# Gelu statistics by transposes and a VectorE sum, with the reciprocal rms and the input scaling moved, in a fused adaLN-attention-FFN kernel

**Trace summary.** One profiled execution on the slowest core, in us unless ns is written; L12 is line 12 of the kernel. 1 busy time (PEld: TensorE's weight loads), 2 busy tenths in 40 slices (PEclk: granted clock), 3 DMA queues, 4 the chain that ended last, 5 costly groups with the idle time before them and its releaser, 6 DMA issues.

```text
span 1106.9 us, 24395 instructions
## 1 busy us (share of the span) xinstructions
PE 1059.4 (96%) x9463; PEld 669.1 (60%) x9463; DVE 855.8 (77%) x1612; ACT 804.3 (73%) x1370; POOL 556.9 (50%) x367
## 2 busy tenths in 40 slices
PE   8668899999999999999999999999999999999898
PEld 2234566657666665766666566666666566666665
DVE  4777769787887968788786878778787877877656
ACT  4867686868778686877868586786858687684954
POOL 1852290836538092654819274471917446281613
PEclk9879999999999999999999999999999999999999
DMA  9910303131121313122131312103131311212100
GB/s 342 336 36 20 94 9 80 61 77 58 35 68 44 96 44 78 58 43 60 44 97 44 78 59 55 67 28 93 44 77 59 67 56 35 47 39 59 58 20 20
DMA packets 79522, 77.13 MB, mean 70 GB/s; under 512 B 8624, under 2 KB 59952, under 8 KB 78896
## 3 DMA queue, kind: packets, MB, share of 16 engines
q1 hardware_dynamic: 79376, 75.57, 24.3%
q10 hardware_dynamic: 32, 0.01, 0.0%
HBM read 41.85 MB, written 8.40 MB: 45 GB/s over the span
## 4 chain that ended last, share of the span: by engine, by line
PE 88%; DVE 4%; ACT 3%; issue 1%; POOL 1%; DMA 1%; SPq 1%; ACTq 0%; DVEq 0%
PE F L952 10%; PE F L953 10%; PE F L783 10%; PE F L785 9%; PE QB L714 4%; PE QB L715 3%; PE QA L714 3%; PE QB L716 3%; PE QA L715 3%; PE QA L716 3%; PE T L999 3%; PE SB L842 2%; PE SA L842 2%; PE PV L859 2%; PE PV L858 2%; PE PV L857 2%
## 5 line engine op out<-in xcount | busy, mean ns | idle before, releaser
L952 PE MATMUL F<-yT_hi,fc_t 128*128 128x256 f16 x1024 | 227.6, 274 | 0.0
L953 PE MATMUL F<-yT_lo,fc_t 128*128 128x256 f16 x1024 | 227.3, 274 | 0.0
L664 POOL TENSOR_TENSOR rqk<-ssq,half 128x16 f32<-128x16 f32 x64 | 193.4, 3028 | 48.0 <-DVE ssq L1481 48.0
L783 PE MATMUL F<-proj_t,hs 128*128 128x512 f16 x512 | 195.0, 381 | 0.0
L785 PE MATMUL F<-proj_t,hs 128*128 128x512 f16 x512 | 194.8, 380 | 0.0
L633 POOL TENSOR_TENSOR acc<-acc,hg 128x512 f32<-128x512 f32 x96 | 149.8, 1561 | 15.7 <-ACT hg L1118 2.8
L1442 DVE SCALAR_TENSOR_TENSOR hs<-hg,g_inv,hs 128x512 f16<-128x512 f32 x128 | 105.1, 821 | 63.8 <-ACT hs L1123 63.6
L633 POOL TENSOR_TENSOR acc<-hg 128x512 f32<-128x512 f32 x16 | 20.3, 1267 | 210.7 <-ACT hg L1118 197.7
L1118 ACT ACTIVATE hg<-F,g_fc 128x512 f32<-128x512 f32 x128 | 87.3, 682 | 47.1 <-PE F L953 47.1
L640 POOL TENSOR_TENSOR acc<-acc,hq 128x512 f32<-128x512 f32 x90 | 114.0, 1267 | 14.0 <-ACT hq L1189 5.8
L627 POOL TENSOR_TENSOR rs<-var,half 128x1 f32<-128x1 f32 x32 | 17.6, 550 | 201.6 <-DVE var L1310 201.6
(11 more groups left out here) (239 smaller groups left out, 2732.8 us busy)
## 6 DMA issues: line engine op xcount, KB each, us to landing
stk<-qkT SPq DMA_DIRECT2D x128, 128.0 KB, 2.4
xtok<-in_x SPq DMA_DIRECT2D x17, 512.0 KB, 3.9
xT_sb<-in_xT SPq DMA_DIRECT2D x16, 512.0 KB, 3.5
stk<-qkT SPq DMA_DIRECT2D x128, 64.0 KB, 2.1
xres<-in_x SPq DMA_DIRECT2D x15, 512.0 KB, 3.6
out<-xres SPq DMA_DIRECT2D x15, 512.0 KB, 2.8
stk<-in_w_emb SPq DMA_DIRECT2D x4, 512.0 KB, 7.0
fc_t<-in_w_qkv SPq DMA_DIRECT2D x2, 1024.0 KB, 11.2
```

The lines of the kernel that those rows point to most:

```text
L664: pool.tensor_tensor(rqk[:, n % 2, :], ssq[:, n % 2, :], half[:, :], ALU.pow).then_inc(rqk_r, 1)
L783: pe.matmul(FB[t][:, :], hs[:, 0, k // 2, col:col + P], proj_t[:, k, :], start=(k == 0), stop=False)
L952: pe.matmul(dst, w, yT_hi[:, k, :], start=(k == 0), stop=False)
L953: mm = pe.matmul(dst, w, yT_lo[:, k, :], start=False, stop=(k == KT - 1))
```

**Old kernel.**

| | before |
|---|---|
| median of 3 runs | 1107.61 us (1107.48 to 1108.66) |
| profiled execution, its own time | 1108.78 us |
| its span | 1106.9 us |
| TensorE (PE) busy | 1059.4 us, 96% |
| VectorE (DVE) busy | 855.8 us, 77% |
| ScalarE (ACT) busy | 804.3 us, 73% |
| GpSimd (POOL) busy | 556.9 us, 50% |
| VectorE idle before p_lo (L1459), for ScalarE's p_hi | 38.0 us (bank SA) and 27.9 us (bank SB) |
| waits of TensorE between 500 and 620 us | none |

**Computes.**

```python
xn  = rms_norm(x, g_norm) * (1 + scale(cond)) + shift(cond)
q, k, v = split_heads(xn @ W_qkv)                 # 16 heads of 32
attn = softmax(rms_norm(q) @ rms_norm(k).T * 32 ** -0.5)
o = attn @ v;  y = o + o @ W_out
h = gelu(layer_norm(y) @ ternary(w_fc).T)         # 2048 hidden
out = x + layer_norm(h) @ ternary(w_proj).T       # absmax_quant here only clips
```

**Patch.** The row sums of the folded gelu outputs and squares were matmuls with a column of ones, four float32 matmuls with one output column each. Now the four blocks are transposed into bank T, and VectorE sums them along the free axis and scales the sums in an instruction of its own. From iteration 1 on, GpSimd computes 1/rms (`rx`) at the start of the iteration, ahead of the gelu sums, and not in head 3; its way through DRAM to `rx_all` is issued around the row of maxima; and VectorE scales the input in heads 1 to 4, one piece in each, and not in heads 12 and 13. Iterations up to 0 keep their order.

```diff
+EARLY_RMS_AT = 3
-FOLD_AT, RMS_AT, RS2_AT, STAT_AT, OUT1_AT = 10, 3, 12, 14, 15
+FOLD_AT, SECOND_RMS_AT, RS2_AT, STAT_AT, OUT1_AT = 10, 3, 12, 14, 15
-SCALE_AT = {12: (0, 1), 13: (2, 3)}
+SCALE_AT, SECOND_SCALE_AT = {1: (0,), 2: (1,), 3: (2,), 4: (3,)}, {12: (0, 1), 13: (2, 3)}
 def rms_at(i):
-    return FIRST_RMS_AT if isinstance(i, int) and i == -1 else RMS_AT
+    return FIRST_RMS_AT if i == -1 else SECOND_RMS_AT if i == 0 else None
+def scale_at(i):
+    return SECOND_SCALE_AT if i == 0 else SCALE_AT
...
# sync engine
+            def store_rms(b):
+                sp.wait_ge(rx_r, nth(b, 1, 1))
+                sp.dma_start(rx_row, rx[:, :]).then_inc(ld_row, 16)
...
+                if pre is not None and not early(pre) and not held(pre) and not held(qkv):
+                    store_rms(pre)
                 if att is not None and not first(att):
                     maxima_row(i, att)
+                if pre is not None and not early(pre) and not held(pre) and not held(qkv):
+                    spread_rms(pre)
...
-                if pre is not None and not early(pre):
-                    sp.wait_ge(rx_r, nth(pre, 1, 1))
-                    sp.dma_start(rx_row, rx[:, :]).then_inc(ld_row, 16)
-                    if not held(pre):
-                        spread_rms(pre)
+                if held(pre) or held(qkv):
+                    store_rms(pre)
+                if held(qkv):
+                    spread_rms(pre)
...
# GpSimd
+                def rms(b):
+                    pool.wait_ge(msx_r, nth(b, 1, 1))
+                    pool.tensor_tensor(rx[:, :], msx[:, :], half[:, 0:TT], ALU.pow).then_inc(rx_r, 1)
...
+                if pre is not None and not early(pre) and rms_at(i) is None:
+                    rms(pre)
                 if ffn is not None:
...
-                    if h == rms_at(i) and pre is not None:
-                        pool.wait_ge(msx_r, nth(pre, 1, 1))
-                        pool.tensor_tensor(rx[:, :], msx[:, :], half[:, 0:TT], ALU.pow).then_inc(rx_r, 1)
+                    if pre is not None and (h == rms_at(i) or h == EARLY_RMS_AT and early(pre) and rms_at(i) is None):
+                        rms(pre)
...
# TensorE
                         for s in range(2):
                             for t in range(TT):
-                                mm = pe.matmul(T[:, s * TT + t:s * TT + t + 1], accf[:, s, t * P:(t + 1) * P],
-                                               ones[:, 0:1], start=True, stop=True)
+                                mm = pe.transpose(T[:, (s * TT + t) * P:(s * TT + t + 1) * P],
+                                                  accf[:, s, t * P:(t + 1) * P], ident[:, :])
...
# VectorE
-                        dve.tensor_scalar(st[:, :, :].rearrange("p s t -> p (s t)"), T[:, 0:2 * TT], 1.0 / F, None,
-                                          ALU.mult).then_inc(unturned, 1)
+                        dve.tensor_reduce(st_sum[:, :], T[:, :].rearrange("p (c n) -> p c n", n=P), AX, ALU.add
+                                          ).then_inc(unturned, 1)
                         dve.wait_ge(unturned, turn(i, ("stats", 0)) + 1)
+                        dve.tensor_scalar(st[:, :, :].rearrange("p s t -> p (s t)"), st_sum[:, :], 1.0 / F, None,
+                                          ALU.mult).then_inc(st_r, 1)
+                        dve.wait_ge(st_r, nth(ffn, 1, 1))
...
-                    if pre is not None and not early(pre) and not held(pre) and h in SCALE_AT:
-                        for k in SCALE_AT[h]:
+                    if pre is not None and not early(pre) and not held(pre) and h in scale_at(i):
+                        for k in scale_at(i)[h]:
                             scale_input(pre, k)
```

More of the change, by code:

```diff
@@ L303, in adaln_ffn_kernel @@
         st = sb("st", [P, 2, TT])
+        st_sum = sb("st_sum", [P, 2 * TT])
         st2 = sb("st2", [P, TT])
@@ L419, in adaln_ffn_kernel @@
         fold_r = sem("fold_r")
+        st_r = sem("st_r")
         st2_r = sem("st2_r")
```

**Outcome.** Run time stayed within half a per cent, down by 0.25%.

The changed kernel takes 1105.23 us (median of 16 runs, 1102.93 to 1106.81) against 1107.47 us for the kernel before (16 runs). The ratio is 0.9975 with a 95% interval of 0.9969 to 0.9982: a real gain of a quarter of a per cent, about 2.7 us by the ratio and 2.2 us by the two medians, where 4.8 us were forecast. The profiled execution has a span of 1103.4 us.

The account below looks back on a forecast made before the run. TensorE, busy for 96% of the span, was taken to bound the kernel. Savings of 14 x 0.31 + 0.42 = 4.8 us, with the moves off the path, gave 1102.8 us, range 1100.0 to 1105.6.

Parts of the forecast that it names:

- What the statistics save: TensorE, gelu statistics: four transposes replace eight one-column passes, 0.47 us for 0.89 us, saving 0.42 us in each of 16 statistics.
- The wait for bank T: Head 13: piece transposes wait until VectorE's sum has left bank T, so TensorE keeps 0.31 of 0.42 us in 14 iterations.
- the release: Between the end of VectorE's sum at 550.63 and the start of the piece transposes: bank T free at about 550.70.
- The last statistics: The one statistic without piece transposes behind it: TensorE keeps all of the 0.42 us.
- The moves, called off the path: Input scaling, four pieces of about 0.45 us in heads 1 to 4, and GpSimd's 0.69 us power do not move the end.
- the slack that was forecast: VectorE's wait for p_hi in heads 1 to 4, 66 us over the run; about 0.69 us at the first two head norms' transposes.
- The strongest way to the other side: GpSimd's delay reaches head 4's transposes, scaling delays p_lo, each 0.4 us per iteration: about 1111 us; slower by over 0.2%: 0.04.

**Why the direction was right and the size was not.**

The main cause of the measured gain is that the gelu statistics hold TensorE for 0.46 us in each iteration in place of 0.89 us, in a stream that has next to no holes to absorb it. More than half of that is lost again, because TensorE then waits in heads 13 and 15 for VectorE. The numbers that show both: with the sum over bank T issued ahead of the normalization of head 12, and nothing else changed, both waits were gone and the kernel took 0.9941 of the time of the kernel before (1100.53 us against 1108.14 us, about 6.5 us by the ratio), while the change as made is at 0.9975, about 2.7 us. Both times include the moves of 1/rms and of the input scaling, which alone are worth nothing.

The forecast of 1102.8 us was 2.4 us too low: the measured 1105.23 us lies only 0.4 us inside the upper end of the stated range.

- **What the statistics save.** The forecast was 0.89 - 0.47 = 0.42 us per iteration. Measured are 0.89 - 0.46 = 0.43 us. Right.
- **The wait for bank T.** The forecast said that the transposes of the fourth piece of q and k must wait until the new sum has left bank T, and that this takes back 0.11 us. The mechanism was right: the sum runs from 484.65 to 485.33 in the new trace, 0.68 us, at the very phase that was forecast. The term that was mis-sized is the release: 0.07 us were put between the end of the sum and the start of the transposes, a figure that rested on no row, and the trace shows 0.15 us (485.33 to 485.48). TensorE keeps 0.25 us at this point, not 0.31.
- **A second wait that the sum did not have.** The same longer chain on VectorE delays `p_lo` of head 13, and the scores of head 15 wait for it: 1.22 us after those of head 14, in place of 1.17. This leaves 0.18 to 0.19 us per iteration. Over 14 iterations it is 14 x 0.18 = 2.5 us and not 14 x 0.31 = 4.3 us, and these 1.8 us are most of what the result lacks to the forecast. The forecast followed the new work on VectorE to its first reader and stopped there.
- **The last statistics.** The forecast added 0.42 us for one statistic without transposes behind it. The trace has two of them, at the end of the run; they hold TensorE for 0.60 and 0.49 us where it was 0.91 us each, which saves 0.7 us. With it the terms add up to 3.2 us, against 2.2 to 2.7 us measured. Where the rest goes stays open: three periods of the new trace are longer than the others by 0.03 to 0.14 us, and the first iterations differ from trace to trace by more than this.
- **The moves, called off the path.** For themselves they are: with the moves alone the kernel took 1108.06 us against 1108.14 us. The delay of GpSimd's first powers and the scaling in heads 1 to 4 found the slack that was forecast. But the step "the moves are off the path" missed what they are for. Two scaling pieces stood in head 12 behind the statistics and ahead of the reading of bank PV and of `p_lo`. With the statistics changed alone, the pieces in their old place, the kernel took 1113.72 us against 1108.14 us. There the scores of head 15 came 2.04 us after those of head 14: TensorE waited 0.66 us until VectorE had read bank PV, and 0.20 us more for `p_lo`. The gain of 0.43 us on TensorE turned into a loss of 0.63 us per iteration. The moves are worth 8 to 9 us in this kernel once the sum is on VectorE (ratios 1.0057 and 0.9975 to the kernel before), and nothing before. No run moved 1/rms and the scaling apart from each other.
- **The strongest way to the other side** was that the moves disturb heads 2 to 4. It did not come about; the danger lay in heads 12 to 15, where the moves took work away.

**What to carry to other kernels.**

Where an engine is full, work taken out of its stream is a gain only as far as the next wait allows, so follow the new work on the helper engine to every later reader, not only to the first. Put such work into idle time that the helper has anyway: here one instruction, moved from behind a wait for another engine to ahead of it, was worth more than the change itself (a ratio of 0.9941 in place of 0.9975). A move that is worth nothing alone can be what another change needs; undo each half by itself before calling one of them idle.

**What the runs showed of the hardware.**

**Waits that the list of waits does not show.** Records of pipelined matmuls overlap: the small ones of the values are 0.18 us long and start every 0.025 us. In the changed kernel the transposes of the fourth piece start 0.20 us behind the last of them (485.28 to 485.48) where they started 0.03 us behind it before. This hole of 0.17 us appears in no wait of TensorE, although it came in all 14 iterations that have the pair. With the statistics changed alone, TensorE lost 0.87 us in an iteration between two groups of scores; the list shows 0.50 us of it. In a full stream, starts are to be compared with starts.

**VectorE and GpSimd block each other.** The split of the gelu outputs reads two tensors in SBUF and took 0.75 us undisturbed. With 1/rms ahead of the sums on GpSimd, the sums begin 0.9 us after the start of the mean square and not 0.2 us. Three adds of GpSimd in the changed kernel:

```profile
450.03 1.26 POOL L652 TENSOR_TENSOR acc<-hg 128x512 f32<-128x512 f32 x1
...
451.44 1.54 POOL L652 TENSOR_TENSOR acc<-acc,hg 128x512 f32<-128x512 f32 x1
...
453.12 1.53 POOL L652 TENSOR_TENSOR acc<-acc,hg 128x512 f32<-128x512 f32 x1
```

and the splits on VectorE, one ahead of them and three that start inside them:

```profile
448.46 0.74 DVE L1462 SCALAR_TENSOR_TENSOR hs<-hg,g_inv,hs 128x512 f16<-128x512 f32 x1
...
450.39 1.45 DVE L1462 SCALAR_TENSOR_TENSOR hs<-hg,g_inv,hs 128x512 f16<-128x512 f32 x1
...
451.77 1.75 DVE L1462 SCALAR_TENSOR_TENSOR hs<-hg,g_inv,hs 128x512 f16<-128x512 f32 x1
...
453.78 1.42 DVE L1462 SCALAR_TENSOR_TENSOR hs<-hg,g_inv,hs 128x512 f16<-128x512 f32 x1
```

A split that starts inside an add ends 0.55 us after the add: the adds end at 451.29, 452.98 and 454.65, the splits at 451.84, 453.52 and 455.20. This holds for all 74 splits of the changed kernel that take over 0.8 us, and for all 35 of the kernel before. The other way round, adds that start while a split is under way take 1.53 to 1.54 us (the median of 79 in each kernel), and the 124 that start with neither a split nor the residual update of VectorE under way take 1.26 to 1.28 us. The splits and the adds are the same in both kernels, only their phase moved: 77 of the 128 splits start inside an add where 64 did, on the mean 0.63 us after its start and not 1.13 us, and their mean time rose from 0.82 to 1.13 us. It rose so in every run with the moves and in none without them. The Trainium skill, "SBUF — State Buffer", section "SBUF: two separate sides", describes a port pair that VectorE and GpSimd share as an exclusive lock, held for a whole instruction; among the VectorE instructions that take part it names those with two SBUF inputs, against a GpSimd instruction that reads SBUF. The trace agrees: `p_lo`, whose first input is in PSUM, stays at 0.68 to 0.69 us in both kernels, inside an add or not, while `hs`, with both inputs in SBUF, grows.

**A float32 matmul with one column is not cheap.** It came as two records, each with a weight load of 0.192 us (128 records for 64 matmuls). A float32 transpose with 128 columns came as one, with a weight load of 0.14 us, and four of them held TensorE for 0.46 us where the four matmuls held it for 0.89. The Trainium skill, "TensorE: Matmul & The Clock Gate", "Part 4: PE-mode transpose", gives about 275 ns for a transpose inside a kernel, measured in bf16. The float32 records here have a median of 273 ns, which agrees; in the stream each takes only 0.46 / 4 = 0.115 us, since they overlap.
